# A transformer layer on eight cores: loads in halves, turned products on two other engines, and expert weights spread from SBUF rows

**Profile.** The page is one execution under the profiler, slowest core; times in us unless marked ns, Lnnn a source line. Parts: engine busy times, 40 slices in busy tenths (PEclk is TensorE's granted clock), DMA queues, the critical chain, the costliest instruction groups (busy, mean ns, idle before and its releaser), DMA issues.

```text
span 165.1 us, 3147 instructions; the slowest of 8 cores (157.2 to 165.1 us)
## 1 busy us (share of the span) xinstructions
PE 137.8 (83%) x1165; PEld 84.5 (51%) x1165; DVE 99.5 (60%) x205; ACT 79.1 (48%) x154; POOL 77.6 (47%) x130
## 2 busy tenths in 40 slices
PE   6796993889999999889679999943979979997850
PEld 2232632655545445445234344733969777885850
DVE  6099589758989898978902180520574815545631
ACT  0326602197879687797973339330119322352001
POOL 8603908259535368668992123006259050906011
PEclk9998799557999999999965569998799999999996
DMA  3870460101244712504100000599100008980002
GB/s 61 212 228 0 120 184 6 48 0 28 68 137 124 162 56 95 149 2 99 52 4 0 0 4 8 72 212 204 21 0 4 2 10 179 212 182 4 0 0 64
DMA packets 9616, 12.44 MB, mean 75 GB/s; under 512 B 1680, under 2 KB 6224, under 8 KB 9592
## 3 DMA queue, kind: packets, MB, share of 16 engines
q1 hardware_dynamic: 8176, 10.92, 28.1%
q10 hardware_dynamic: 1424, 1.31, 2.9%
HBM read 8.75 MB, written 0.59 MB: 57 GB/s over the span
## 4 chain that ended last, share of the span: by engine, by line
PE 52%; DVE 14%; ACT 13%; issue 11%; DMA 4%; POOL 3%; POOLq 1%; SPq 0%; DVEq 0%; ACTq 0%
PE psO L946 11%; PE psR L933 8%; ACT probs L712 7%; PE psO L996 5%; PE psA L896 5%; DMA near_table<-in_near 4%; PE psR L774 4%; PE psA L903 3%; PE psA L763 3%; PE psA L765 2%; PE psA L764 2%; PE psR L996 2%; PE psR L769 2%; DVE a L430 1%; PE psR L854 1%
## 5 line engine op out<-in xcount | busy, mean ns | idle before, releaser
L712 ACT ACTIVATE probs<-psR 128x512 f32<-128x512 f32 x80 | 42.9, 603 | 21.2 <-PE psR L933 21.1
L555 POOL TENSOR_SCALAR_AFFINE_SELECT probs<-probs 128x512 f32<-128x512 f32 (+1 forms) x40 | 21.9, 548 | 28.9 <-ACT probs L712 23.2
L946 PE MATMUL psO<-probs,v 128*18 128x512 f32 (+3 forms) x256 | 25.2, 474 | 0.0
L896 PE MATMUL psA<-ks,qs 64*128 64x128 bf16 (+3 forms) x128 | 21.8, 324 | 3.3 <-DVE mx L1063 1.5
L733 ACT ACTIVATE silus<-psA 128x512 f32<-128x512 f32 x18 | 10.7, 598 | 28.2 <-PE psA L765 28.2
L933 PE MATMUL psR<-qs,ks 64*128 64x384 bf16 (+3 forms) x128 | 22.3, 336 | 1.7 <-ACT probs L712 1.7
L1063 DVE TENSOR_REDUCE mx<-psA 128x2 f32<-128x1024 f32 x16 | 19.6, 1224 | 2.6 <-PE psA L903 2.2
L996 PE MATMUL psO<-w2c,a 128*128 128x128 f32 x96 | 14.2, 287 | 7.5 <-POOL a L430 5.8
L903 PE MATMUL psA<-bits 64*128 64x64 bf16 (+1 forms) x256 | 19.2, 217 | 0.0
L933 PEld LDWEIGHTS psR<-qs,ks 64*128 64x128 bf16 x128 | 6.5, 98 | 21.8 <-issue 9.6
L903 PEld LDWEIGHTS psA<-bits 64*128 64x128 bf16 x256 | 14.9, 102 | 5.3 <-issue 1.1
(11 more groups left out here) (150 smaller groups left out, 253.6 us busy)
## 6 DMA issues: line engine op xcount, KB each, us to landing
probs<-bounce_c SPq DMA_DIRECT2D x2, 640.0 KB, 9.1
qs<-parts SPq DMA_DIRECT2D x12, 96.0 KB, 2.2
a<-in_w SPq DMA_DIRECT2D x2, 576.0 KB, 3.9
qs<-bounce_c SPq DMA_DIRECT2D x2, 512.0 KB, 8.3
ks<-bounce_c SPq DMA_DIRECT2D x2, 512.0 KB, 11.6
ks<-parts SPq DMA_DIRECT2D x9, 96.0 KB, 2.1
w2c<-in_w SPq DMA_DIRECT2D x1, 576.0 KB, 4.2
xt<-in_xt SPq DMA_DIRECT2D x2, 256.0 KB, 7.3
```

Source lines behind the costliest of these rows:

```text
L555: nc.gpsimd.affine_select(out=at, in_=at, compare_op=ALU.is_ge, fill=0.0, base=0, pattern=pattern, channel_multiplier=-1).then_inc(causal_ ...
L712: nc.scalar.activation(probs[:, j % 2, 2 * u + half, :], ring_bank("b", 2 * s + half)[:, :], ACT.Exp, scale=SCALE).then_inc(ring_freed_act, 1)
L896: nc.tensor.matmul(slot[:, T * half + at:end], qs[b][rows, pair, P * qt:P * qt + P], ks[b][rows, pair, 0:P * qt + P], start=True, stop=False)
L946: last = nc.tensor.matmul(psO[32 * hq:32 * hq + TWO, P * kt:T], v[j // GROUPS][:, kt, 4 * (j % GROUPS) + hq, :], probs[:, j % 2, unit, at: ...
```

**Timings so far.**

| | us |
|---|---|
| median of 3 runs (range) | 164.58 (164.25 to 166.26) |
| the profiled execution: its own time | 166.84 |
| the profiled execution: span of its slowest core, core 3 | 165.1 |
| the profiled execution: spans of the 8 cores | 157.2 to 165.1 |

**Computes.**

```python
def layer(x, ...):                    # x is (16, 512, 128) f32
    x = layernorm(x + attention(x))   # 16 heads of 8 channels, RoPE, causal softmax, projection with bias
    return layernorm(x + ffn(x))

def ffn(x):                           # one row per token
    scores = softmax(x @ gate_w.T)    # 16 experts in 4 groups
    # the 2 groups with the largest maximum stay, then the 4 best experts of them; c is their score, else 0
    h1 = einsum('td,edi->tei', x, w1)
    h3 = einsum('td,edi->tei', x, w3)
    a = silu(h1) * h3
    y = einsum('tei,eid,te->td', a, w2, c)
    z = (silu(x @ ws1) * (x @ ws3)) @ ws2
    return y + z
```

**Patch.**

- The first x and the table of the near channels are each loaded in two halves of 64 partitions, one on SyncE's queue and one on ScalarE's; the small table goes first on SyncE's queue, and the chooser ahead of the sine table.
- For the second sequence ScalarE reads the two turned products out of PSUM with their bias (`take_opened`) and GpSimd multiplies them with the sine; VectorE keeps the two plain ones, at two steps instead of one. One of the near copies goes from ScalarE to VectorE. The v product of the second sequence comes two steps earlier.
- The expert weights are no longer written to DRAM. For each chunk one DMA reads the two rows of `ct` in SBUF and writes each to 64 partitions; each chunk has a semaphore of its own.
- The last three chunks' `down` run tile by tile over all three chunks; statistics, roots and the final normalisation follow in two halves, and the last tiles are stored one by one.
- TensorE multiplies zeros five times at step -5 and six times behind the last attention product; the 14 zero products of the start take their zeros from another tile.

```diff
-ITEM_AFTER = {3: ("tc", 1), 5: ("td", 1), 11: ("y1", 0)}
+ITEM_BETWEEN = {2: [("ta", 3)], 3: [("tb", 1)], 6: [("te", 1)], 8: [("ct", 1)]}
+ITEM_AFTER = {3: [("tc", 1)], 5: [("td", 1)], 11: [("y1", 1), ("y1", 2), ("y1", 3)]}
...
-           18: [13, 14, 15, 16, 17]}
+           18: [13, 14]}
+TAIL = (15, 16, 17)
...
-WARM = 14
-CHOSEN_PARTS = [[(0, 4), (4, 8)], [(0, 1), (1, 3), (3, 8)]]
+WARM, WARM_AT, WARM_BETWEEN = 14, {-5: 5}, 6
...
-OPENING_AT = {-9: (0, "v"), -8: (1, "ks"), -7: (1, "q"), -6: (1, "qs"), -5: (1, "k"), -1: (1, "v")}
-ROPE_AT = -5
+OPENING_AT = {-9: (0, "v"), -8: (1, "ks"), -7: (1, "qs"), -6: (1, "q"), -5: (1, "k"), -3: (1, "v")}
+TAKE_AT = {-7: "ks", -6: "qs"}
+TAKEN_NO = {name: n + 1 for n, name in enumerate(TAKE_AT.values())}
+TURN_AT = {-7: "ks", -6: "qs"}
+ROPE_AT = {-6: "q", -5: "k"}
 SPLIT_AT = {-3: (0, 0), -2: (1, 0), -1: (0, 1), 0: (1, 1), 1: (0, 2), 2: (1, 2)}
 ROUND_AT = {-2: (0, 0), -1: (1, 0), 0: (0, 1), 1: (1, 1)}
-COPY_V_AT = 0
+COPY_V_AT = -2
...
-            part = [n for n, (first, end) in enumerate(CHOSEN_PARTS[b]) if first <= ch < end][0]
-            engine.wait_ge(chosen_loaded[b][part], 16 * 2)
+            engine.wait_ge(chosen_loaded[b][ch], 16)
...
-            sp.dma_start(xt[0][:, :], xt_in[:, 0:T]).then_inc(xt_loaded[0], 16)
-            sp.dma_start(near_table[:, :], near_in).then_inc(near_table_loaded, 16)
+            sp.dma_start(table[:, :], small_in).then_inc(small_loaded, 16)
+            sp.dma_start(xt[0][0:HALF, :], xt_in[0:HALF, 0:T]).then_inc(xt_loaded[0], 16)
+            sp.dma_start(near_table[0:HALF, :], near_in[0:HALF, :]).then_inc(near_table_loaded[0], 16)
...
-                sp.dma_start(bounce_c[b], ct[b][:, :]).then_inc(c_bounced, 16)
-                sp.wait_ge(c_bounced, 16 * (b + 1))
-                for part, (first, end) in enumerate(CHOSEN_PARTS[b]):
-                    for half in range(2):
-                        rows = bounce_c[b].rearrange("(c two) n -> two c n", two=2)[half:half + 1, first:end, :]
-                        if b == 0:
-                            dst = (qs, ks)[part][0][HALF * half:HALF * half + HALF, :, :].rearrange("p a n -> p (a n)")
-                            dst = dst.bitcast(F32).rearrange("p (c n) -> p c n", n=T)
-                        else:
-                            dst = flat[HALF * half:HALF * half + HALF, first:end, :]
-                        sp.dma_start(dst, rows.broadcast_to([HALF, end - first, T])).then_inc(chosen_loaded[b][part], 16)
+                for ch in range(NCH):
+                    two = ct[b][2 * ch:2 * ch + 2, :].rearrange("p (a n) -> p a n", a=1)
+                    sp.dma_start(chosen[b][ch], two.broadcast_to([2, HALF, T])).then_inc(chosen_loaded[b][ch], 16)
...
-            sp.dma_start(ov[1][:, TT // 2:TT, :], res[1][:, TT // 2:TT, :]).then_inc(out_stored, 16)
-            sp.wait_ge(out_stored, 16 * 3)
+            sp.dma_start(ov[1][:, 3:4, :], res[1][:, 3:4, :]).then_inc(out_stored, 16)
+            sp.wait_ge(out_stored, 16 * 4)
...
+            def turn_second(name):
+                side = names.index(name) // 2
+                pool.wait_ge(taken, TAKEN_NO[name])
+                pool.wait_ge(roped_ready[side], 1)
+                nc.gpsimd.tensor_tensor(rope_sin[:, side, :], opened[:, side, :], sin[:, :], ALU.mult).then_inc(turned_ready[side], 1)
...
-            root(3, 2)
+            for half in range(2):
+                pool.wait_ge(spread_ready, 4 + half)
+                tiles = slice(2 * half, 2 * half + 2)
+                nc.gpsimd.tensor_tensor(rstd[2][:, tiles], var[:, tiles], minus_half[:, tiles], ALU.pow).then_inc(rstd_ready, 1)
...
-            act.dma_start(table[:, :], small_in).then_inc(small_loaded, 16)
+            act.dma_start(xt[0][HALF:P, :], xt_in[HALF:P, 0:T]).then_inc(xt_loaded[0], 16)
+            act.dma_start(near_table[HALF:P, :], near_in[HALF:P, :]).then_inc(near_table_loaded[1], 16)
             act.dma_start(wqk[:, :], wqk_in).then_inc(wqk_loaded, 16)
+            act.dma_start(chooser[:, :, :, :].rearrange("p n a m -> p (n a m)"), chooser_in.bitcast(BF16)).then_inc(chooser_loaded, 16)
...
                 nc.scalar.copy(qs[0][:, pair, :], NEAR_BANK[pair][0]).then_inc(near_copied, 1)
-                nc.scalar.activation(ks[0][:, pair, :], NEAR_BANK[pair][1], ACT.Identity, bias=ones_row).then_inc(near_copied, 1)
+                if pair:
+                    nc.scalar.activation(ks[0][:, pair, :], NEAR_BANK[pair][1], ACT.Identity, bias=ones_row).then_inc(near_copied, 1)
...
+            def take_opened(name):
+                act.wait_ge(opening_product, OPENING_NO[1, name])
+                i = names.index(name)
+                nc.scalar.activation(opened[:, i // 2, :], OPENING_BANK[1][name], ACT.Identity,
+                                     bias=bcol[:, i:i + 1]).then_inc(taken, 1)
...
-                    nc.tensor.matmul(bank[:, :], noughts[:, 0:P], noughts, start=True, stop=True)
-
-            pe.wait_ge(noughts_ready, 1)
+                    nc.tensor.matmul(bank[:, :].rearrange("p (t k) -> p t k", t=TT), nil[:, :],
+                                     nil[:, :].rearrange("p (a k) -> p a k", a=1).broadcast_to([P, TT, P]), start=True, stop=True)
+
+            pe.wait_ge(nil_ready, 1)
...
+                if s in WARM_AT:
+                    pe.wait_ge(taken, TAKEN_NO["ks"])
+                    keep_warm(psO, WARM_AT[s])
...
+            wait_ring(use_no("ta", NQ // 2 - 1))
+            keep_warm(ring_bank("ta", NQ // 2 - 1), WARM_BETWEEN)
...
+            for t in range(TT):
+                for m in TAIL:
+                    if t == 0:
+                        wait_hidden_values(pe, m)
+                    last = nc.tensor.matmul(y_tile(1, t), hidden_values(m)[:, P * t:P * t + P], w2c[:, columns(m)],
+                                            start=False, stop=(m == TAIL[-1]))
+                last.then_inc(tile_added, 1)
...
+            dve.wait_ge(near_chosen, 2)
+            nc.vector.tensor_scalar(ks[0][:, 0, :], NEAR_BANK[0][1], ones_row, None, ALU.add).then_inc(near_copied_vector, 1)
...
-                if s == ROPE_AT:
-                    for i in range(4):
-                        rope(1, i)
+                if s in ROPE_AT:
+                    rope(1, names.index(ROPE_AT[s]))
...
-            for k in range(1, 4):
-                norm2(1, k)
-            for t in range(TT // 2, TT):
-                last = nc.vector.tensor_scalar(res[1][:, t, :], y_tile(1, t), mv[2][:, t, 0:1], rstd[2][:, t:t + 1],
-                                               ALU.subtract, ALU.mult)
-            last.then_inc(res_ready[1], 1)
+
+            def tail_statistics(half):
+                for t in (2 * half, 2 * half + 1):
+                    dve.wait_ge(tile_added, t + 1)
+                    own(nc.vector.bn_stats(st[:, t, :], y_tile(1, t)))
+                    own.wait()
+                    own(nc.vector.bn_aggr(mv[2][:, t, :], st[:, t, :]))
+                own.wait()
+                tiles = slice(2 * half, 2 * half + 2)
+                nc.vector.tensor_scalar(var[:, tiles], mv[2][:, tiles, 1], EPS, None, ALU.add).then_inc(spread_ready, 1)
+
+            tail_statistics(0)
+            dve.wait_ge(rstd_ready, 4)
+            nc.vector.scalar_tensor_tensor(out=shift[1][:, 0:2], in0=mv[2][:, 0:2, 0], scalar=-1.0, in1=rstd[2][:, 0:2],
+                                           op0=ALU.mult, op1=ALU.mult).then_inc(scales_ready, 1)
+            tail_statistics(1)
+            dve.wait_ge(rstd_ready, 5)
+            for t in (3, 2):
+                nc.vector.tensor_scalar(res[1][:, t, :], y_tile(1, t), mv[2][:, t, 0:1], rstd[2][:, t:t + 1],
+                                        ALU.subtract, ALU.mult).then_inc(res_ready[1], 1)
```

More of the change, by code:

```diff
@@ L80 @@
 ITEM_AT_STEP = item_table()
-ITEM_BETWEEN = {2: ("ta", 3), 3: ("tb", 1), 6: ("te", 1), 8: ("ct", 1)}
-ITEM_AFTER = {3: ("tc", 1), 5: ("td", 1), 11: ("y1", 0)}
+ITEM_BETWEEN = {2: [("ta", 3)], 3: [("tb", 1)], 6: [("te", 1)], 8: [("ct", 1)]}
+ITEM_AFTER = {3: [("tc", 1)], 5: [("td", 1)], 11: [("y1", 1), ("y1", 2), ("y1", 3)]}
 def items_of_chunk(n):
-    return [items[n] for items in (ITEM_BETWEEN, ITEM_AFTER) if n in items]
+    return ITEM_BETWEEN.get(n, []) + ITEM_AFTER.get(n, [])
 HIDDEN_AT_STEP = {37: 0, 39: 1}
@@ L227, in layer_kernel @@
         flat = probs[:, :, :, :].rearrange("p a u n -> p (a u) n")
-        noughts = flat[:, 0, 0:T // 2].bitcast(BF16)
         ot = sb("ot", [P, T])
@@ L274, in layer_kernel @@
             rest = early("rest", [P, 2, T])
+            opened = early("opened", [P, 2, T])
             parts = [early(f"parts{b}", [P, 2, SPLIT, T], BF16) for b in range(B)]
@@ L293, in layer_kernel @@
                    for n in range(PAIRS // 2)], [flat[:, n, :] for n in range(NCH)]]
-        bounce_c = nc.dram_tensor("bounce_c", [B, NEXP, T], F32, kind="Internal").ap()
         psA = [ctx.enter_context(nc.psum_tensor(f"psA{i}", [P, 2 * T], F32)) for i in range(2)]
```

(83 more changed lines are left out.)

**Outcome.** Change in run time: +65.4%.

The changed kernel takes 273.87 us (median, 272.29 to 276.34) beside 165.42 us of the kernel before in the same comparison: a ratio of 1.654 (95% interval 1.625 to 1.683). It is slower by about 108 us. The ratio leaves out executions like the one of 276.34 us, in which the cores of one die were granted a clock of 0.67 to 0.72 and the others 0.74 to 0.78.

A forecast was written before the change was run, and what follows sets the result against it. The prediction took the kernel as a chain whose limit changes by stage, with TensorE waiting or about to at four places. Savings of 4.75 + 1.5 + 1.5 + 1.5 + 1.3 + 1.2 + 1.0 - 1.0 = 11.8 us gave 153.5 us (149.5 to 159.5).

The forecast's parts named there:

- A chunk's 256 KB should be there 3 to 4 us after `ct`: Spread of the first sequence's expert weights: one chunk lands in SBUF some 3 to 4 us after `ct`, before TensorE needs it.
- TensorE's wait: Before the first sequence's first weighted down: TensorE's wait for the expert weights goes away, saving 4.75 us.
- slow products behind it: Right after TensorE's wait, where the granted clock is 0.72: slow products go away, saving about 1.5 us.
- at the second sequence: Second spread of expert weights, started later and holding TensorE for less: 1.5 us saved.
- The way to the other side: Spread: 64 reads of one SBUF row at a third of DRAM broadcast's rate, kernel near 170 us; chance of slower 0.04.
- earlier near table: Opening: the near table, in halves and ahead of most other loads, lands some 1.5 us earlier.
- two turned products off VectorE: First scores, paced by VectorE: giving away two turned products of 0.66 us saves 1.3 us.
- v product earlier: Just ahead of step 0: the v product of 2.00 us leaves this place, 1.2 us of it counted as saved.
- end: End of the kernel: statistics shrink from four tiles to one behind the last product, with the aggregation about 1.0 us saved.
- zero products: Six zero products put about 1 us on TensorE's path, counted as a cost of 1.0 us.
- The middle of the attention: Middle of the attention, where TensorE is nearly always busy: its length stays the same.

**Why the prediction was wrong.**

The forecast was 153.5 us, between 149.5 and 159.5, with 0.91 for faster. Measured were 273.87 us. The main cause is the spread of the expert weights from SBUF rows. All 64 copies of a chunk's two rows are read out of two neighbouring partitions, and these give 25 GB/s together, so each chunk of 256 KB takes 10.3 us, where TensorE can use one about every 2.3 us (in the kernel before two of its weighted products, the downs, began at 118.96 and 121.24 us); 16 chunks take 165.2 us in a row. With this part alone put back to the way through DRAM the kernel took 161.06 us, and this part alone in the kernel before took 277.6 us. With the two source rows 8 partitions apart, and bytes, engines and targets the same, the rate was 51 GB/s and the time 196.39 us; with the rows 2 apart it was 25 GB/s and 272.95 us. That the source rows lie so close is the larger limit, and behind it stands a second: a DMA whose outermost index has two rows keeps two engines busy (share 0.12 to 0.14 of 16), which even from DRAM moved no more than 50 GB/s, 204.83 us in all. No run had many engines and distant source rows together, so what a spread from SBUF could reach at best stays open.

Point by point:

- **"A chunk's 256 KB should be there 3 to 4 us after `ct`": the step that failed.** It was worked out from DMAs between SBUF tiles that landed 96 KB in 2.2 us. Those read 96 different partitions once each; the new ones read two partitions 64 times each. 256 KB in 3 to 4 us are 66 to 87 GB/s; the spread ran at 25. A rate measured on a source of 96 partitions was carried over to a source of two. The first chunk's weighting began 12.4 us after the issue, and each next one 10.4 to 10.8 us later. The 7.75 us that the spread was to save (4.75 for TensorE's wait, 1.5 for slow products behind it, 1.5 at the second sequence) turned into a loss of 112.8 us (273.87 less 161.06). The forecast also asked only when the first chunk would be there, and not how fast the next fifteen follow: with the source rows 8 apart TensorE waited for nothing before its first weighted down, and the kernel still took 196.39 us.
- **The way to the other side was named, and its rate mis-sized.** The prediction said that reads of one row might run at a third of the DRAM broadcast's rate, over 3.5 us for a chunk, and the kernel then end near 170 us, with a chance of 0.04 for slower. The rate was an eighth (25 GB/s, beside 198 with the weights put back through DRAM), and a chunk took 10.3 us. The 16 DMAs in a row take 165.2 us of the changed kernel's span of 272.8 us, and with rows 8 apart 86.7 us (98.22 to 184.97) of 194.7; what lies ahead of them and behind them is 107.6 and 108.0 us, so the pace of the supply sets the end. An estimate from this: 16 chunks of 3.5 us on top of 107.6 us would have given a span of 164 us. So an end near 170 us is not far off for 3.5 us a chunk; it was the 3.5 us that did not hold. (With the weights put back through DRAM the two feed-forward parts took 57.45 us for 16 chunks, 3.6 us each.)
- **The number of engines was not looked at.** The kernel before reads with 64 copies as the outermost index of each DMA; the change has 2 rows outermost. The Trainium skill states it (DMA: Bandwidth & Descriptors, Why a DMA increments its semaphore by 16 and not by 1): the number of engines is the largest up to 16 that divides, in the source's and the target's pattern alike, the size of the slowest index with more than one entry. The runs agree: shares of 0.12 to 0.14 with 2 outermost, 0.90 with 64.
- **The rest of the change came out near the forecast in its total, and in part by luck.** Its terms were 1.5 (earlier near table) + 1.3 (two turned products off VectorE) + 1.2 (v product earlier) + 1.0 (end) - 1.0 (zero products) = 4.0 us; with the spread put back it brought 4.65 us (165.71 less 161.06; the interval of the ratio, 0.962 to 0.979, is 3.5 to 6.3 us). Three parts can be seen on the slowest core of each. The near table's first use moved from 8.40 to 7.76 us, 0.6 where 1.5 were forecast. The first second-score product moved from 32.59 to 29.89 us, 2.7 in all where 4.0 were forecast for the opening. From the last product's end to the end of the span went 6.0 us before (159.12 to 165.1) and 5.05 us after (154.95 to 160.0), 0.9 where 1.0 was forecast. The opening thus brought 1.3 us less than its terms, mostly in the near table. The feed-forward part, from the copy of the first sequence's weights to the last product's end, made up for it: it took 58.6 us before (100.54 to 159.12) and 57.45 us after (97.5 to 154.95), 1.1 us less where the terms had 1.0 us more for the zero products. What shortened it, no run takes apart.
- **The middle of the attention keeps its length: right within a few tenths.** From the first second-score product to the copy of the first sequence's weights went 67.95 us before (32.59 to 100.54) and 67.6 us with the spread put back (29.89 to 97.5).
- **The zero products' 1.0 us fell outside the path.** The six behind the attention's last product run from 101.03 to about 102.5 us in the changed kernel, and the next `hidden` starts 1.1 us after that last product. TensorE then waits for the first weights anyway: 4.36 us in the changed kernel, 3.02 us with the weights put back through DRAM.

**What to carry to other kernels.**

For a broadcast by DMA, the bytes don't tell the time: count how many different source partitions, and how far apart, they are read from, and how many entries the outermost index has. A way through DRAM that looks like a detour can be the faster one; here the same 4 MB came at up to 198 GB/s from DRAM and at 25 GB/s from two neighbouring SBUF rows. And where one engine's program takes its chunks in order, a supply that is slower than the demand is paid at every chunk, so compare the pace of the supply with the pace of the demand before adding up the single waits that go away.

**What the runs showed of the hardware.**

- SBUF rows as a DMA's source: two neighbours, or two rows 2 apart, 25 GB/s together; two rows 8 apart, 51 GB/s. With one row in each DMA, several DMAs at once and 14 engines busy, it was 27 to 29 GB/s with peaks of 46 to 67 GB/s once in about four rows, 31 GB/s in the mean.
- Two DMA engines moved 50 GB/s from DRAM to SBUF in 2 KB rows, 25 each, though the kernel before showed only 11.6 GB/s for each busy engine from 103 to 113 us, with most of the 16 at work. A rate for one engine can't be taken from a stretch in which many are busy; the first reading of the changed kernel's trace (13 GB/s for each engine, so the engines are at their usual pace) was wrong for that reason.
- A DMA share of 0.90 stood beside 31 GB/s. The share counts packets under way and is high as well when all engines wait for the same source.
